# Transposing the normalized tokens by DMA instead of on TensorE

**Trace summary.** The page is one execution under the profiler, slowest core; times in us unless marked ns, Lnnn a source line. Parts: engine busy times, 40 slices in busy tenths (PEclk is TensorE's granted clock), DMA queues, the critical chain, the costliest instruction groups (busy, mean ns, idle before and its releaser), DMA issues.

```text
span 1244.1 us, 16859 instructions; the slowest of 8 cores (1232.5 to 1244.1 us)
## 1 busy us (share of the span) xinstructions
PE 1127.0 (91%) x6021; PEld 519.8 (42%) x6021; DVE 632.0 (51%) x1087; ACT 487.7 (39%) x807; POOL 21.6 (2%) x41
## 2 busy tenths in 40 slices
PE   0036699999999999999999999999999999999998
PEld 0023344444444444444444444444444444444443
DVE  0113556657484665748566574755655723333333
ACT  0334573645647374555736456473423300000000
POOL 1110000000000000000000000000000000000000
PEclk9976899999999999999999999999999999999999
DMA  9991102016021202612021120204669199999996
GB/s 177 155 194 68 68 1 102 35 68 170 1 102 34 102 27 76 126 78 102 1 103 37 67 102 1 102 1 102 97 120 201 51 316 334 326 325 328 323 343 246
DMA packets 38975, 162.16 MB, mean 130 GB/s; under 512 B 4809, under 2 KB 7277, under 8 KB 33005
## 3 DMA queue, kind: packets, MB, share of 16 engines
q1 hardware_dynamic: 23357, 96.90, 23.5%
q0 software_dynamic: 6320, 30.63, 14.5%
q10 hardware_dynamic: 9216, 33.56, 6.7%
HBM read 143.46 MB, written 48.23 MB: 154 GB/s over the span
## 4 chain that ended last, share of the span: by engine, by line
PE 63%; DVEq 10%; DVE 8%; ACT 5%; issue 5%; DMA 4%; SPq 2%; ACTq 2%
PE ps L294 30%; PE ps L514 18%; PE ps L272 8%; DVEq L624 5%; ACT sb_dump L822 3%; SPq L90 2%; DMA sb_x_sl<-x 2%; DVE sb_xn_tm L581 2%; ACTq L821 2%; PE ps L257 2%; DVEq L618 2%; PE ps L521 1%; DVE sb_a_sb L625 1%; DVEq L605 1%; DVEq L579 1%
## 5 line engine op out<-in xcount | busy, mean ns | idle before, releaser
L294 PE MATMUL ps<-sb_xn_f,sb_wp 128*128 128x512 bf16 x3072 | 687.3, 380 | 0.0
L294 PEld LDWEIGHTS ps<-sb_xn_f,sb_wp 128*128 128x128 bf16 x3072 | 297.3, 98 | 350.0 <-issue 5.8
L619 DVE SCALAR_TENSOR_TENSOR sb_a_sb<-sb_g_sb,sb_s_sb 128x512 f32<-128x512 f32 x128 | 88.6, 692 | 249.0 <-ACT sb_s_sb L881 243.4
L878 ACT ACTIVATE sb_g_sb<-ps,sb_cols 128x512 f32<-128x512 f32 x128 | 87.6, 684 | 214.3 <-PE ps L294 213.9
L802 DVE TENSOR_TENSOR sb_xo<-ps,sb_xo 128x1024 f32<-128x1024 f32 x64 | 75.3, 1218 | 169.0 <-PE ps L521 169.0
L629 DVE TENSOR_TENSOR_SCAN sb_ys<-sb_a_sb,sb_ys,sb_b_sb 128x512 bf16<-128x512 f32 x120 | 154.0, 1284 | 8.9
L881 ACT ACTIVATE sb_s_sb<-ps,sb_cols 128x512 f32<-128x512 f32 x128 | 87.5, 684 | 114.1 <-PE ps L294 114.0
L514 PE MATMUL ps<-sb_Wo,sb_yo 128*128 128x512 bf16 x576 | 127.4, 379 | 0.0
L272 PE MATMUL ps<-sb_xn_f,sb_w1t 128*128 128x512 bf16 x512 | 121.8, 383 | 2.0 <-DVE sb_xn_f L588 2.0
L622 DVE SCALAR_TENSOR_TENSOR sb_b_sb<-ps,sb_cols,sb_g_sb 128x512 f32<-128x512 f32 x128 | 95.6, 747 | 39.8 <-PE ps L294 39.7
L514 PE MATMUL ps<-sb_Wo,sb_ys 128*128 128x512 bf16 x448 | 99.3, 379 | 0.0
(11 more groups left out here) (153 smaller groups left out, 389.5 us busy)
## 6 DMA issues: line engine op xcount, KB each, us to landing
sb_x_sl<-x SPq DMA_DIRECT2D x32, 1024.0 KB, 6.9
sb_xo<-x SPq DMA_DIRECT2D x32, 1024.0 KB, 36.4
out<-sb_xo ACTq DMA_DIRECT2D x64, 512.0 KB, 10.7
ys_out<-sb_ys SPq DMA_DIRECT2D x14, 1024.0 KB, 3.9
sb_yo<-ys_out SPq DMA_DIRECT2D x9, 1024.0 KB, 41.8
sb_wp<-wp_pk POOLq DMA_DIRECT2D x8, 768.0 KB, 10.8
sb_cw<-Whh_pk POOLq DMA_DIRECT2D x6, 1024.0 KB, 15.8
sb_ys<-ys_out SPq DMA_DIRECT2D x5, 1024.0 KB, 39.2
```

The lines of the kernel that those rows point to most:

```text
L294: mm = pe.matmul(W[w_bank(g)], t.wp[:, j].rearrange("p (c k m) -> p c k m", c=3, k=ND)[:, c, k], t.xn_f[:, ph % 3, k, :], start=(k == 0), ...
L619: ve.scalar_tensor_tensor(t.a_sb, t.g_sb[:, j % 2, :], -2.0, t.s2_sb[:, j % 2, :], ALU.mult, ALU.mult)
L878: se.activation(t.g_sb[:, j % 2, :], W[w_bank(g)], AF.Sigmoid, bias=t.bpw[:, j:j + 1]).then_inc(sem["se_g"], 1)
```

**Old kernel.**

- time, median of 3 runs: 1246.38 us (1245.48 to 1246.93)
- the profiled execution: 1246.18 us; span 1244.1 us on its slowest core
- TensorE matmul busy: 1127.0 us, 91% of the span
- VectorE busy: 632.0 us, 51%
- ScalarE busy: 487.7 us, 39%
- chain that ended last: TensorE 63%, VectorE's queue 10%, VectorE 8%, ScalarE 5%, DMA 4%
- granted TensorE clock, mean by core: 0.979 to 0.983

**Task.**

```
xn  = layernorm(x)                                  # x: 8 x 8192 x 1024, f32
# layer a: a gated linear recurrence over the 8192 tokens
w, k = (xn @ Wp + bp)[first, second third];  u = xn @ Wu + bu
g   = sigmoid(w);  s_t = g*(s*tanh(k) + u) + (1-g)*s;   a = s @ Wo + bo
# layer b: slot router
h   = gelu([xn, mean(slots)] @ w1 + b1);  logits = (h @ w2 + b2)/(|tau| + 0.1)
alpha = softmax over the top 8 of 64 logits, else 0
slots' = GRU(alpha^T xn / sum(alpha), slots), attention among slots, layernorm, @ wvp
b   = (alpha @ slots') @ wo + bo
out = x + a + b
```

**Change tried.** For each tile, SyncE waits for the normalization (and, from the fourth tile on, for the last gate matmuls that read the same `xn_f` buffer) and issues four transposing DMAs, each of 128 tokens x 1024 features in bf16, on the queue that also loads x and stores the recurrence's results. The next x load is issued behind them, and the store behind that. The transposes on TensorE and the copies on VectorE are gone. The hidden matmuls wait for the DMAs of their tile, and take over the waits on PSUM banks that the transposes had.

```diff
+    def transpose_xn(p):
+        sy.wait_ge(sem["ve_ln"], p + 1)
+        if p >= 3:
+            sy.wait_ge(sem["pe_u"], (p - 2) * ND)
+        for i in range(TPT):
+            sy.dma_start_transpose(out=t.xn_f[:, p % 3, :, i * 128:(i + 1) * 128],
+                                   in_=t.xn_tm[:, p % 2, i, :]).then_inc(sem[f"ld_xf{p % 3}"], 16)
+
     load_x(0)
...
     for p in range(1, 4):
-        sy.wait_ge(sem["ve_ln"], p)
+        transpose_xn(p - 1)
         load_x(p)
     for ph in range(NPH):
+        if ph + 3 < NPH:
+            transpose_xn(ph + 3)
+        if ph + 4 < NPH:
+            load_x(ph + 4)
         if ph < NSPILL:
             sy.wait_ge(sem["ve_ys"], ph * ND + ND)
             sy.dma_start(out=t.d_ys[ph], in_=t.ys[:, ph % 2, :, :]).then_inc(
                 sem[f"st_ys{ph % 2}"], 16)
-        if ph + 4 < NPH:
-            sy.wait_ge(sem["ve_ln"], ph + 4)
-            load_x(ph + 4)
...
-    def xn_transposes(p, g):
...
-        for kk in range(2):
-            for i in range(TPT):
-                k = 2 * g + kk
-                mm = pe.transpose(Xb[g % 2][:, kk * 512 + i * 128:kk * 512 + (i + 1) * 128],
-                                  t.xn_tm[:, p % 2, i, k * 128:(k + 1) * 128], t.ident)
-        mm.then_inc(sem["pe_xT"], 1)
...
     def hidden(p, jh):
         if jh == 0:
...
-            pe.wait_ge(sem["ve_xnf"], p * 4 + 4)
+            pe.wait_ge(sem[f"ld_xf{p % 3}"], 64 * (p // 3 + 1))
             if p >= 1:
                 pe.wait_ge(sem["se_aT"], p)
-        elif jh == 3:
+        elif jh == 1:
+            if p == 0:
+                pe.wait_ge(sem["ve_s0f"], 1)
+            else:
+                pe.wait_ge(sem["se_l"], p)
+        elif jh == 2:
+            if p == 0:
+                pe.wait_ge(sem["ve_biash"], 1)
+            else:
+                pe.wait_ge(sem["se_hf"], p * 4 - 1)
+            if p >= 5 and p % 2 == 1:
+                pe.wait_ge(sem["ve_gh"], min((p - 3) // 2, 3))
+        else:
             pe.wait_ge(sem["se_hf"], p * 4 + 1)
...
-                    if g == 3:
-                        xn_transposes(p, 0)
-                        xn_transposes(p, 1)
-                    elif g == 4:
-                        xn_transposes(p, 2)
-                        xn_transposes(p, 3)
-                    elif g in (7, 8, 9, 12):
+                    if g in (7, 8, 9, 12):
                         hidden(p, (7, 8, 9, 12).index(g))
...
-    def xn_feature(p):
-        for g in range(4):
-            ve.wait_ge(sem["pe_xT"], p * 4 + g + 1)
-            ve.tensor_copy(t.xn_f[:, p % 3, 2 * g:2 * g + 2, :].rearrange("p k n -> p (k n)"),
-                           Xb[g % 2][:, 0:1024]).then_inc(sem["ve_xnf"], 1)
```

More of the change, by code:

```diff
@@ L57 @@
     + [f"ld_wp{j}" for j in range(ND)]
-    + ["ld_x0", "ld_x1", "st_ys0", "st_ys1"]
+    + ["ld_x0", "ld_x1", "ld_xf0", "ld_xf1", "ld_xf2", "st_ys0", "st_ys1"]
     + [f"ld_cw{i}" for i in range(3)] + ["ld_xw0", "ld_xw1", "ld_fw", "ld_wqk", "ld_wv",
@@ L62 @@
     + [f"st_o{i}" for i in range(NXB)]
-    + ["pe_s0T", "pe_bh", "pe_xT", "pe_h", "pe_l", "pe_slot", "pe_aT", "pe_w", "pe_k", "pe_u",
+    + ["pe_s0T", "pe_bh", "pe_h", "pe_l", "pe_slot", "pe_aT", "pe_w", "pe_k", "pe_u",
        "pe_gh", "pe_den", "pe_siT", "pe_gi", "pe_snT", "pe_qk", "pe_sc", "pe_atT", "pe_v",
        "pe_c", "pe_st", "pe_yT", "pe_svT", "pe_svw", "pe_o"]
-    + ["ve_pre", "ve_s0f", "ve_smf", "ve_biash", "ve_var", "ve_ln", "ve_xnf", "ve_max8",
+    + ["ve_pre", "ve_s0f", "ve_smf", "ve_biash", "ve_var", "ve_ln", "ve_max8",
        "ve_alpha", "ve_b", "ve_ys", "ve_gh", "ve_den", "ve_si", "ve_sif", "ve_rz", "ve_nin",
@@ L437, in tensor_program @@
             slots(p - 1)
-        for g in range(4):
-            xn_transposes(p, g)
         for jh in range(4):
@@ L741, in vector_program @@
     for p in range(2):
-        xn_feature(p)
         top8(p)
@@ L750, in vector_program @@
             recurrence(ph, j)
-            if j == 0 and p < NPH:
-                xn_feature(p)
             if j == 4 and p < NPH:
```

**Effect.** Slower: a run takes 2.2% more time than it did.

The changed kernel takes 1276.3 us (median of 4 runs, 1262.1 to 1295.0) where the kernel before takes 1246.7 us: 1.0216 times as long, 95% interval 1.0137 to 1.0295, so slower, by 1.4 to 3%. The profiled execution took 1278.2 us.

A forecast was written before the change was run, and what follows sets the result against it. TensorE was taken to set the pace, with late transposing DMAs making it wait. A net loss of 1.8 us in about 13 phases, 23 us, on top of 1246 us was given as 1265 us, range 1207 to 1375 us.

The forecast's parts named there:

- The transposes hold TensorE up by 2.6 us a phase, 36 us in all, all on the path: In a middle phase, two transpose bursts each delay TensorE 0.90 us, plus 0.79 us waiting for a PSUM copy; 14 phases.
- 7.6 us are free between the normalization and the hidden matmuls; a loss begins beyond that: Between a tile's last normalization and its first hidden matmuls: 10.2 us before, 7.6 us without transposes; net balance at 10.2 us.
- The DMAs take 12 us, so each phase loses 1.8 us: Each tile's four DMAs take twice a plain 1 MB load's 6.0 us; 12 - 10.2 us lost in about 13 phases, 23 us.
- The x loads behind the transposes: Next x loads queue behind the transposes; ScalarE's statistics began 11.2 us after load issue; counted as hidden in the same wait.
- The strong way to the other side: The transposing DMAs land as fast as plain loads, 6.0 us, giving 1210 us; chance of faster 0.42.

**Why the prediction was right on the time and wrong on the cause.**

I forecast slower, 1265 us in a range of 1207 to 1375 us, and the kernel takes 1276.3 us. The direction and the size came out by luck: the loss does not lie where I put it.

- **The main cause.** The first tile's four transposing DMAs go out while the weights are still being loaded, and beside that traffic they are slow: on the core that became the slowest they occupied their queue for 64.68 us, where a usual tile's occupy it for 5.37 us. The first hidden matmuls, which had started at 61.4 us on that core, started at 124.3 us, and the first gate matmuls 63.1 us later than before (18.1 to 63.1 us, core by core). With tile 0 alone transposed by DMA the kernel took 1285.1 us, 37.7 us over the kernel before; with tile 0 alone left on TensorE, 1235 us; with all tiles by DMA but the remaining weights held back until tile 0 was transposed, 1234.7 us. That fits no cause that is spread over the tiles. How the weight traffic slows the transposes stays open.
- **"The transposes hold TensorE up by 2.6 us a phase, 36 us in all, all on the path": right.** A middle phase went from 53.50 to 50.96 us. With weight loads held back both at the first tile and at the last, the stretch of the 16 phases fell from 868.6 to 834.8 us on one core, 33.8 us.
- **"7.6 us are free between the normalization and the hidden matmuls; a loss begins beyond that": right as a bound.** Where the DMAs were done in 7.3 us, TensorE did not wait; where issuing took 6.27 us and not 5.37, it waited 0.55 us.
- **"The DMAs take 12 us, so each phase loses 1.8 us": the step that failed.** This was a doubled plain load. The tile is complete after 7.3 us, and TensorE waited 2.9 us in 12 middle phases together. A middle phase got 2.5 us shorter instead. Besides, the sum as written, 1246 + 23, is 1269 us and not the 1265 us that I named; nothing in the prediction accounts for the rest.
- **What the sum left out.** I took one delay for all tiles, from a quiet phase, although the page before shows the DMA engines busy in nine tenths or more in the first three of its 40 slices of 31 us:

```profile
DMA  9991102016021202612021120204669199999996
```

There the same four DMAs took 26 to 65 us, by core. Tile 15 was the second such place: two weight parts wait for the same event as its DMAs and go out with them; TensorE waited 10.7 us, and holding the two parts back made the kernel 14.6 us faster.
- **The x loads behind the transposes: right.** ScalarE waited 35.4 us for x between 200 and 900 us, and the phases got shorter all the same.

So the total came out near the forecast because a forecast loss of 23 us over the phases, which wasn't there, stood in for a loss at the start and at the last tile, which was. The strong way to the other side that I named, 1210 us if the DMAs land like plain loads, is close to what the change gives with the weights held back at both places: 1220 us.

What remains at the start of that kernel: on one core the first gate matmuls come at 130.1 us, not 120.1. Tiles 0 and 1 have no work to hide their DMAs behind, and tile 1's now meet the held-back weights: they occupied their queue for 12.33 us, and TensorE waited 15.27 us for them, against 5.46 us and 8.89 us in the run with tile 0 alone left on TensorE. So about 6 of these 10 us, an estimate across two runs and cores, are still a collision; holding the weights back past tile 1 was not tried. 33.8 us won and 10.0 us lost are 23.8 us; that core's span went from 1242.5 to 1218.8 us.

**What to carry to other kernels.**

A transfer that replaces compute has to be priced at each place where it is issued, not once: look up, slice by slice, what else is on the DMA engines at that time, above all in the prologue and at events for which several queues wait. Where it must come early, hold back the bulk loads whose data is needed later; two waits on a semaphore turned this change from 2.2% slower into 2.1% faster. And spans that spread over the cores after a change (35 us here, 12 us before) went here with a contention, not with a cost paid in every phase; they are a reason to look for one.

**What the runs showed of the hardware that I had not expected.**

- The transposes, cut into small packets, suffered far more beside bulk loads than these did. A packet of theirs took 0.021 us with the weights held back and 0.108 us beside them, and the tile's DMAs needed 64.68 us in place of 5.37. Whether the packets' size or the transposing makes them so sensitive was not tried. The bulk loads suffered too: the three `Whh` parts landed in a median of 53.3 us, on the same core before in 26.5 us. The Trainium skill, page "DMA: Bandwidth & Descriptors", section "Rules for kernel authors", says that DMAs issued from different engines run on the same 16 DMA engines and interleave; the trace agrees, with both queues busy in the same 40 us. Whether the engines take turns packet by packet was not tried.
- Here the transposing DMAs, from SBUF to SBUF, are about half as fast as the plain loads of x. This is the row of bandwidth from 240 to 260 us after, in slices of 0.5 us; tile 3's transposes begin in it, and the x load follows:

```profile
GB/s 0 0 0 0 0 0 0 0 0 0 5 206 206 152 214 198 169 210 195 175 214 184 200 115 369 410 385 426 393 319 221 295 238 262 254 426 434 401 475 426
```

The transposes move about 200 GB/s, the x load about 400. The Trainium skill, page "Advanced Engine Details and Errata", section "X-Bar Transpose (TRN2)", calls transposing DMAs as fast as regular ones, at 350-400 GB/s; the trace does not agree.

- A wait can cost more than its length. After the 10.71 us of waiting at tile 15 the granted clock from 885 to 888.5 us was 0.50, the lower level of 1.2 GHz, and eight matmuls took 3.57 us in place of 1.89; from 860 to 874 us it had been 1.00.
